# Attention scores of a head pair on two 64-row tiles of TensorE instead of one zero-padded 96-row product each

### Which function is being tuned?

```python
# x: 4 sequences x 1024 positions x 256 features; H = 16 heads, KV = 4 key heads, D = 16
q = rope(x @ wq.T + bq)          # (B, 16, S, 16)
k = rope(x @ wk.T + bk)          # (B, 4, S, 16), each used by G = 4 heads
v = x @ wv.T + bv
scores = einsum('bhqd,bhkd->bhqk', q, k)
scores = where(causal, -inf, scores)
attn = softmax(scores / sqrt(D)) # over 1024 keys
out = einsum('bhqk,bhkd->bhqd', attn, v) @ wo.T + bo
# then a binarized FFN beside it, and a second layer: gated cumulative attention + NVFP4 FFN
```

### What does the change do?

Each head's 48 rows (49 with one shift row) now lie at the start of a 64-row half of the array: rows 0 to 48 and 64 to 112. The keys are written into both halves of one copy of `ks`; the zero fills go. A score matmul reads one half only, so the two heads of a pair use different row tiles, and each writes its own PSUM bank. In a unit the two head products are issued next to each other, and the mask products follow, still over 128 rows; the narrow units that shared one bank take two. In the block loop the two heads of a pair are issued together, and the units placed behind either come after both. The tables for the mask become 256 wide and are made on GpSimd a little later.

```diff
-PAIR = 2 * STACK
-SHIFT = PAIR
-ROWS = PAIR + 2
+HALF_ROWS = P // 2
+SHIFT = STACK
+ROWS = STACK + 1
...
+def score_rows(i, rows):
+
+    return slice(HALF_ROWS * (i % 2), HALF_ROWS * (i % 2) + rows)
...
-    one_bank = diagonal and 2 * width <= CW
     for half in range(2):
-        mm_ = nc.tensor.matmul(scores[:, half, :], qs[0:PAIR, 2 * g + pair, qt * P:qt * P + P],
-                               ks[0:PAIR, half, g, k0:k0 + width],
-                               start=not (one_bank and half), stop=not diagonal)
-        if diagonal and not one_bank:
-            mm_ = nc.tensor.matmul(scores[:, half, width - P:width], identb[:, :], future[:, :],
+        rows = score_rows(half, STACK)
+        mm_ = nc.tensor.matmul(scores[:, half, :], qs[rows, 2 * g + pair, qt * P:qt * P + P],
+                               ks[rows, 0, g, k0:k0 + width], start=True, stop=not diagonal)
+    if diagonal:
+        whole = slice(HALF_ROWS, HALF_ROWS + P)
+        for half in range(2):
+            mm_ = nc.tensor.matmul(scores[:, half, width - P:width], identb[:, whole], future[:, whole],
                                    start=False, stop=True)
-    if one_bank:
-        mm_ = nc.tensor.matmul(scores[:, :, width - P:width], identb[:, :],
-                               future[:, None, :].to_broadcast([P, 2, P]), start=False, stop=True)
...
-    return G * (groups_before(n) + rows_tile(n)) + G - 1
+    return G * (groups_before(n) + rows_tile(n)) + G // 2
...
-                    for i in range(G):
-                        u = G * k + i
+                    for first in range(0, G, 2):
+                        if G * k + first == rows_block(n) and n + 1 < NI:
+                            max_rows(n + 1)
+                        for i in (first, first + 1):
+                            u = G * k + i
...
+                            rows = score_rows(i, ROWS)
+                            nc.tensor.matmul(ps[:, score_bank(u), off:CW], ks[rows, 0, g, kt * P:kt * P + P],
+                                             qs[rows, 2 * g + i // 2, c * CW + off:c * CW + CW],
+                                             start=True, stop=True).then_inc(score_ready, 1)
-                        if i == 2 and k >= LAG:
+                        if first and k >= LAG:
                             weigh(k - LAG)
-                        for m, unit in PLACED.get((n, j, i), ()):
-                            max_unit(m, *unit)
+                        for i in (first, first + 1):
+                            for m, unit in PLACED.get((n, j, i), ()):
+                                max_unit(m, *unit)
```

More of the change, by code:

```diff
@@ L86, in sem @@
         return ctx.enter_context(nc.semaphore("kept_" + name))
-    return {"ident": sb("ident", [P, P]), "identb": sb("identb", [P, P], BF16), "future": sb("future", [P, P], BF16),
+    return {"ident": sb("ident", [P, P]), "identb": sb("identb", [P, 2 * P], BF16), "future": sb("future", [P, 2 * P], BF16),
             "prefix": sb("prefix", [P, 2]),
@@ L106, in load_keys @@
     for half in range(2):
-        sp.dma_start(f32(kept["ks"][STACK * half:STACK * half + STACK, half, :, c * CW:c * CW + CW]),
+        sp.dma_start(f32(kept["ks"][HALF_ROWS * half:HALF_ROWS * half + STACK, 0, :, c * CW:c * CW + CW]),
                      scratch["k"][c].rearrange("p (d g) s -> (p d) g s", g=KV)).then_inc(kept["qk_in"][c], 16)
@@ L117, in load_queries @@
     sp.wait_ge(kept["qk_out"][c][1 + half], QK_STORED)
-    sp.dma_start(f32(kept["qs"][STACK * half:STACK * half + STACK, pairs, c * CW:c * CW + CW]),
+    sp.dma_start(f32(kept["qs"][HALF_ROWS * half:HALF_ROWS * half + STACK, pairs, c * CW:c * CW + CW]),
                  scratch["q"][c, half].rearrange("p (d j) s -> (p d) j s", d=D)[:, pairs, :]).then_inc(arrived, 16)
@@ L159, in phase_a1 @@
         w_abs, w_bw, w_bt, w_hi, w_lo = sem("w_abs"), sem("w_bw"), sem("w_bt"), sem("w_hi"), sem("w_lo")
-        const, fixed, k_zero = sem("const"), sem("fixed"), sem("k_zero")
+        const, fixed, tables = sem("const"), sem("fixed"), sem("tables")
         x_in = [sem(f"x_in{c}") for c in range(NC)]
@@ L193, in _ @@
             sp.dma_start(kept["prefix"][:, :], prefix_in).then_inc(const, 16)
-            sp.wait_ge(k_zero, 3)
             sp.wait_ge(shift_copied, 16)
-            sp.dma_start(f32(ks[SHIFT:SHIFT + 2, :, :, :]), scratch["shift"]).then_inc(kept["shift_in"], 16)
+            for half in range(2):
+                row = HALF_ROWS * half + SHIFT
+                sp.dma_start(f32(ks[row:row + 1, 0, :, :]), scratch["shift"]).then_inc(kept["shift_in"], 16)
             for c in range(NC):
@@ L219, in _, with mask_tables @@
             nc.gpsimd.memset(ident[:, :], 0.0).then_inc(fixed, 1)
-            nc.gpsimd.memset(future[:, :], 0.0).then_inc(fixed, 1)
             nc.gpsimd.memset(half[:, :], -0.5).then_inc(fixed, 1)
-            pool.wait_ge(fixed, 3)
+            pool.wait_ge(fixed, 2)
             nc.gpsimd.affine_select(out=ident[:, :], in_=ident[:, :], compare_op=ALU.not_equal, fill=1.0,
                                     base=0, pattern=[[-1, P]], channel_multiplier=1).then_inc(fixed, 1)
-            nc.gpsimd.affine_select(out=future[:, :], in_=future[:, :], compare_op=ALU.is_ge, fill=MASKED,
-                                    base=0, pattern=[[-1, P]], channel_multiplier=1).then_inc(fixed, 1)
+            def mask_tables():
+                nc.gpsimd.memset(identb[:, :], 0.0).then_inc(tables, 1)
+                nc.gpsimd.memset(future[:, :], 0.0).then_inc(tables, 1)
+                pool.wait_ge(tables, 2)
+                nc.gpsimd.affine_select(out=identb[:, :], in_=identb[:, :], compare_op=ALU.not_equal, fill=1.0,
+                                        base=HALF_ROWS, pattern=[[-1, 2 * P]], channel_multiplier=1).then_inc(tables, 1)
+                nc.gpsimd.affine_select(out=future[:, :], in_=future[:, :], compare_op=ALU.is_ge, fill=MASKED,
+                                        base=HALF_ROWS, pattern=[[-1, 2 * P]], channel_multiplier=1).then_inc(tables, 1)
             def norm_scales(c):
@@ L246, in lo_part @@
                                         ALU.subtract).then_inc(ql_done, 1)
-            nc.gpsimd.memset(f32(ks[:, 0, :, :]), 0.0).then_inc(k_zero, 1)
             norm_scales(0)
@@ L252, in _ @@
             norm_scales(1)
+            mask_tables()
             pool.wait_ge(const, CONSTS)
             nc.gpsimd.tensor_tensor(bsum[:, :], brow[:, 0, :], brow[:, 1, :], ALU.add).then_inc(fixed, 1)
-            pool.wait_ge(fixed, 7)
+            pool.wait_ge(fixed, 5)
             add_biases(0)
@@ L279, in more_weights @@
                     nc.scalar.activation(wabs_out[:, k, :], wb[:, k, :], ACT.Abs, accum_out=wabs[:, k, :]).then_inc(w_abs, 1)
-                act.wait_ge(fixed, 5)
-                nc.scalar.activation(identb[:, :], ident[:, :], ACT.Copy).then_inc(w_hi, 1)
             def binarized_hi():
@@ L315, in _ @@
             act.wait_ge(const, CONSTS)
-            act.wait_ge(fixed, 7)
+            act.wait_ge(fixed, 5)
             values(0)
@@ L394, in turn_values @@
                 mm_.then_inc(vt_ready, 1)
-            pe.wait_ge(fixed, 5)
+            pe.wait_ge(fixed, 3)
             turn(0)
@@ L402, in _ @@
             project(0, range(4, 6))
-            pe.wait_ge(w_hi, 3 + KE)
+            pe.wait_ge(w_hi, 2 + KE)
             pe.wait_ge(w_lo, 2 + KE)
@@ L411, in _ @@
             turn_values(1)
+            pe.wait_ge(tables, 4)
             pe.wait_ge(qk_in[0], QK_LOADS)
@@ L447, in binarized_lo @@
                 for k in range(KE):
-                    dve.wait_ge(w_hi, 4 + k)
+                    dve.wait_ge(w_hi, 3 + k)
                     nc.vector.tensor_tensor(wl[:, k, W_BIN:W_BIN + E], ps[:, k, 0:E], f32(wh[:, k, W_BIN:W_BIN + E]),
@@ L498, in add_binarized @@
                                         x1[:, t:t + 2, :], ALU.add)
-            nc.vector.memset(f32(ks[:, 1, 0:KV - 1, :]), 0.0).then_inc(k_zero, 1)
             statistics(0)
-            nc.vector.memset(f32(ks[:, 1, KV - 1, :]), 0.0).then_inc(k_zero, 1)
             normalise(0)
@@ L553, in unit_scores @@
 def unit_scores(ps, bank, u):
[L555 to L558, removed]
+    return ps[:, bank:bank + 2, 0:u[3]]
+def score_rows(i, rows):
+    return slice(HALF_ROWS * (i % 2), HALF_ROWS * (i % 2) + rows)
 def unit_products(nc, kept, scores, n, u):
@@ L901, in _ @@
                 for half in range(2):
-                    sp.dma_start(f32(qs[SHIFT + half:SHIFT + half + 1, 2 * g:2 * g + 2, c * CW:c * CW + CW]),
+                    row = HALF_ROWS * half + SHIFT
+                    sp.dma_start(f32(qs[row:row + 1, 2 * g:2 * g + 2, c * CW:c * CW + CW]),
                                  f32(mt[2 * half:2 * half + 2, n % 2, :])).then_inc(shift_in[n % 2], 16)
@@ L1047, in weigh @@
                 mm_.then_inc(pv_done, 1)
-            pe.wait_ge(kept["shift_in"], 16)
+            pe.wait_ge(kept["shift_in"], 2 * 16)
             max_rows(0)
@@ L1056, in _ @@
```

(32 more changed lines are left out.)

### What did one profiled run look like?

How to read it: one execution, slowest core, us unless ns; L and a number is a source line. 1 busy time by engine, 2 the same in 40 slices (tenths; PEclk the granted TensorE clock), 3 DMA queues, 4 the chain that set the end, 5 groups by cost and what they waited for, 6 DMA issues and landing times. The chain is left out here.

```text
span 362.7 us, 4743 instructions; the slowest of 8 cores (354.8 to 362.7 us)
## 1 busy us (share of the span) xinstructions
PE 317.8 (88%) x1758; PEld 222.4 (61%) x1758; DVE 255.9 (71%) x326; ACT 177.7 (49%) x331; POOL 154.3 (43%) x130
## 2 busy tenths in 40 slices
PE   0678888999999999799998866999799977999996
PEld 0467656555545645445444435888677766888885
DVE  5977956669896785953635989699969999932113
ACT  1415100434577675747966742655379912363321
POOL 6236610011332502703412764659644756675430
PEclk9998965569999999969999985989999998999999
DMA  7736698930000101001120101212131220001001
GB/s 185 183 103 171 175 217 232 179 132 1 4 0 8 52 2 59 0 2 61 56 63 0 61 0 48 69 58 90 35 111 49 54 72 2 0 0 60 0 2 58
DMA packets 14618, 24.03 MB, mean 66 GB/s; under 512 B 2770, under 2 KB 5842, under 8 KB 14594
## 3 DMA queue, kind: packets, MB, share of 16 engines
q1 hardware_dynamic: 14596, 23.74, 24.4%
HBM read 19.21 MB, written 4.52 MB: 65 GB/s over the span
## 5 line engine op out<-in xcount | busy, mean ns | idle before, releaser
L586 DVE TENSOR_REDUCE kept_mx<-t_ps 128x2 f32<-128x1024 f32 x64 | 62.9, 1018 | 23.0 <-PE t_ps L568 20.9
L979 ACT ACTIVATE t_pr<-t_ps 128x512 f32<-128x512 f32 (+3 forms) x128 | 49.5, 438 | 45.2 <-PE t_ps L1066 44.1
L1066 PE MATMUL t_ps<-kept_qs,kept_ks 98*128 98x512 f32 (+3 forms) x192 | 63.0, 397 | 2.9 <-ACT t_pr L979 2.1
L568 PE MATMUL t_ps<-kept_ks,kept_qs 96*128 96x512 f32 (+3 forms) x176 | 60.7, 426 | 4.7 <-DVE kept_mx L586 4.4
L943 POOL TENSOR_SCALAR_AFFINE_SELECT t_pr<-t_pr 128x512 f32<-128x512 f32 x32 | 21.5, 672 | 100.9 <-ACT t_pr L979 100.9
L1066 PEld LDWEIGHTS t_ps<-kept_qs,kept_ks 98*128 98x128 f32 x192 | 36.0, 203 | 23.8 <-ACT t_pr L979 15.5
L568 PEld LDWEIGHTS t_ps<-kept_ks,kept_qs 96*128 96x128 f32 x176 | 34.8, 221 | 25.2 <-DVE kept_mx L586 18.3
L1264 POOL TENSOR_TENSOR b_fl<-b_gg,b_fh 128x512 fp32r<-128x512 f32 x23 | 34.9, 1517 | 29.9 <-ACT b_fh L1317 29.6
L976 ACT ACTIVATE t_pr<-t_ps,kept_prefix 128x512 f32<-128x512 f32 x64 | 39.3, 688 | 15.0 <-PE t_ps L1066 14.4
L1044 PE MATMUL t_ps<-t_pr,kept_vv 128*32 128x512 f32 (+3 forms) x384 | 42.7, 518 | 1.8 <-POOL t_pr L943 1.5
L1496 DVE TENSOR_TENSOR b_gg<-b_ps,b_gg 128x512 f32<-128x512 f32 x24 | 16.3, 677 | 35.0 <-ACT b_gg L1310 35.0
(11 more groups left out here) (223 smaller groups left out, 719.6 us busy)
## 6 DMA issues: line engine op xcount, KB each, us to landing
kept_qs<-q_scratch SPq DMA_DIRECT2D x4, 576.0 KB, 9.0
q_scratch<-a_qh SPq DMA_DIRECT2D x4, 512.0 KB, 6.1
early_stage<-in_w_swiglu SPq DMA_DIRECT2D x4, 512.0 KB, 3.9
early_stage<-in_gu_codes SPq DMA_DIRECT2D x8, 256.0 KB, 2.6
early_stage<-in_gu_scales SPq DMA_DIRECT2D x64, 32.0 KB, 2.0
kept_ks<-k_scratch SPq DMA_DIRECT2D x4, 384.0 KB, 6.1
a_xb<-in_x SPq DMA_DIRECT2D x2, 512.0 KB, 7.8
q_scratch<-a_ql SPq DMA_DIRECT2D x4, 256.0 KB, 6.6
```

Source lines behind the costliest of these rows:

```text
L568: mm_ = nc.tensor.matmul(scores[:, half, :], qs[0:PAIR, 2 * g + pair, qt * P:qt * P + P], ks[0:PAIR, half, g, k0:k0 + width], start=not (o ...
L586: return nc.vector.tensor_reduce(dst, scores, AX_X, ALU.max)
L979: nc.scalar.activation(pr[:, k % P_SLOTS, i, off:CW], ps[:, score_bank(G * k + i), off:CW], ACT.Exp, scale=float(D) ** -0.5).then_inc(exp_ ...
L1066: nc.tensor.matmul(ps[:, score_bank(u), off:CW], ks[0:ROWS, i % 2, g, kt * P:kt * P + P], qs[0:ROWS, 2 * g + i // 2, c * CW + off:c * CW + ...
```

### How long did it take before?

| | |
|---|---|
| time, median of 2 | 366.75 us |
| the profiled execution, its own time | 364.43 us |
| its span, slowest core | 362.7 us |
| TensorE busy | 317.8 us (88%) |
| VectorE busy | 255.9 us (71%) |
| ScalarE busy | 177.7 us (49%) |
| GpSimd busy | 154.3 us (43%) |
| mean granted TensorE clock, 8 cores | 0.918 to 0.956 |

### What was expected?

TensorE was taken to set the attention stage's pace: 21.6 us saved by overlap less about 5 for tiling changes left some 16, 6 were given back, so 366.75 - 10 = 357 us, range 349 to 367.

### Did it help?

Change in run time: +18.6%.

The changed kernel takes 435.69 us (median of 11 runs, 433.42 to 437.45) against 367.57 us for the kernel before beside it: a ratio of 1.186, 95% interval 1.182 to 1.190. It is 68 us slower where 10 us less was forecast, and outside the range. In some executions one die of the chip runs longer than the other at a lower clock; of a kernel with such runs the time of the one without is given, with the median of all behind it.

What follows compares the result with a forecast made beforehand.

Steps and rivals of the forecast that it cites:

- TensorE is left with some 16 us less to do: Attention stage: 21.6 us saved by overlapping scores, less about 5 us for tiling changes; 6 of the 16 given back.
- The overlap: Attention scores: 48 full-width block pairs and 46 unit pairs each save 0.23 us on two row tiles, 21.6 us of TensorE.
- The changes of tiling: Around the mask in 56 diagonal units: two changes each, priced at 0.1 us more per unit, about 5 us.
- the block ring: PSUM banks in the attention stage: a pair whose second bank is freed late does not overlap; part of 6 us given back.
- The other side: Mask in attention: 112 tiling changes at a full 0.29 us, 32 against 21.6 saved, near 377 us; slower by over 2%: 0.11.

### Why was the prediction wrong?

**The main cause.** The forecast was 357 us, ten less than before; the kernel takes 435.7. In the attention stage TensorE's granted clock stays at 0.50, 1.2 instead of 2.4 GHz, from about 50 to 270 us (0.50 or 0.51 from 60 to 270 us on each of the eight cores); before, it was back at 1.00 by 80 us and averaged 0.93 over the stage, against 0.52 now. The stage grew from 156.4 to 223.4 us, 67 of the 71 us by which the mean span of the cores grew; the rest lies around it. The 384 products with the values, which the change leaves alone, went from 42.7 to 71.0 us busy. The test that bears this out adds work: with 176 more products over the whole array in the stage, placed in front of the unit scores and overwritten, the clock on core 2 was 1.00 from 60 to 180 us, the mean clock of the stage rose to 0.85, and all eight cores became faster, 402.4 to 424.5 us where the changed kernel's took 428.0 to 433.7. The kernel's own time hardly moved (432.5 us), as some core lost the clock early in every run. The Trainium skill, "TensorE: Matmul & The Clock Gate", Part 1, says that the throttled clock is the default and that activity releases it; the run with added products agrees, with 1.00 on core 2 where the changed kernel had 0.50.

**It takes both halves of the change.** With whole-array scores and only the new order, 388.0 us. With row tiles but the block loop in its old order, 381.8 us. With both, 435.7. Either one costs 15 to 19 us against the kernel before run beside it, and lets the clock come back, late or with lapses; together they hold it at 0.50 to about 270 us. (All three have units with both head products first and two banks each; that part was not run alone.) On row tiles a full-width pair of a unit fills 0.50 us instead of 0.73 at full clock; pairs make the second block wait for ScalarE to free a bank (0.71 us in a pass of about 5 us). Why the two together keep the clock down, and not either, is not shown: how much of the pairs' harm is that wait, how much the overlap of two blocks, and how much the row maxima that move with them, stays open. On a single row tile, with the second head of each pair computed from the first one's queries so that nothing overlaps, the old order brought the clock back on some cores only (410 to 463 us).

**The step that failed** is one the sum never wrote down: that each product would keep costing what it cost at 1.00. "TensorE is left with some 16 us less to do", of which 10 are forecast as won, treats the clock as given; what a change of the clock would cost was put at nothing, without a reason. Four of the eight cores of the kernel before already entered the stage at 0.50 and were back at 1.00 by 80 us; the changed kernel entered at 0.50 on all eight and stayed there. The share of recorded busy time would not have told which: with all scores on one row tile TensorE was busy 39.2 of 40 us at 0.50, and with whole-array scores in the new order one core was busy 20.00 of 20 us at 0.50. Whether the part of the array that works counts is not settled: the added products over half of the rows gave a mean clock of 0.66 against 0.85, but they also took less time.

**The overlap** was right in kind and, for the units, in size. Two 512-column head products of a unit fill 0.73 us on the whole array and 0.50 us on two row tiles, at full clock, a gain of 0.23 as forecast; over all cores the time from the start of such a pair to what follows, where no mask does, has a median of 0.57 us before and 0.34 with row tiles and the old block loop. A block pair on row tiles hardly ran at full clock, so its gain is not shown. First the kernel with only the new order, then row tiles with the old block loop:

```profile
132.21 0.73 PE L564 MATMUL t_ps<-kept_ks,kept_qs 96*128 96x512 f32 x2
132.78 0.12 PEld L568 LDWEIGHTS t_ps<-kept_future,kept_identb 128*128 128x128 bf16 x2 [0.28 <-issue]
...
132.88 0.70 PE L1062 MATMUL t_ps<-kept_qs,kept_ks 98*128 98x512 f32 x2
```

```profile
142.22 0.50 PE L575 MATMUL t_ps<-kept_ks,kept_qs 48*128 48x512 f32 x2
142.65 0.11 PEld L580 LDWEIGHTS t_ps<-kept_future,kept_identb 128*128 128x128 bf16 x2 [0.25 <-issue]
...
142.87 0.57 PE L1073 MATMUL t_ps<-kept_qs,kept_ks 49*128 49x512 f32 x2
```

**The changes of tiling**, from row tiles to the whole array for the mask and back, were priced too low, at 0.1 us for a unit that touches the diagonal. From the start of a full-width masked unit to the start of what follows takes 0.67 us in the first rows above and 0.65 in the second: the overlap's 0.23 us come back as 0.02, so by difference the two changes cost about 0.2 us there at full clock. More hangs on them through the clock: with the mask on row tiles too, and no change inside a unit, the kernel took 410.8 us, 25 less, at a mean clock of 0.60 in the stage instead of 0.52. The Trainium skill, "TensorEngine Tiling (Array Packing)", Key Properties, says that changing the tiling mode drains TensorE; the traces agree: on core 2 the weight loads of the mask waited 17.3 us in 47 places after the change, and 13.9 us in 41 with row tiles and the old loop, against 6.0 us in 27 with the new order on the whole array.

**The order** of the products was left out of the sum. By itself it costs 19 us (388.0 against 368.8 beside it). That the block ring would make a pair's second half wait was named, but only as a loss of overlap.

**The other side**, the case for a slower kernel, was given 377 us, from changes of tiling at full price, which is neither the size nor the mechanism.

### What carries over to other kernels?

Before pricing a TensorE saving at full clock, ask whether what is left of the work in that stretch still earns that clock, above all where the profile shows the stage being entered at 0.50: read the granted clock by window, not over the span. Here row tiles alone and paired blocks alone cost 15 and 19 us, and the two together held the engine at half speed. A quick test is to add whole-array products that are overwritten, and to read the clock and the span of every core: the time of the slowest core hardly moved here (432.5 against 435.7 us), while the median core went from 430.0 to 415.2.

### What was not expected of the hardware?

Cores can get faster with more matmul work: with 176 added products in the stage, from 428.0-433.7 down to 402.4-424.5 us. TensorE can be recorded busy 40.00 of 40 us, on one 64-row tile for its scores, at a granted clock of 0.50, and 20.00 of 20 us on the whole array. And two changes that cost 19 and about 15 us alone cost 68 us together.
